# A graph network kernel: its edge lists taken in periods of three (two picked, one gathered) in place of five (four picked, one gathered)

## The chip, the cores and the metric

The kernel runs on one core of a Trainium2 chip. The metric is the device time of one execution in microseconds (us), the median of several runs. Before the change it is 6115.93 us (three runs, 6114.23 to 6117.9).

## The reference

The reference is a two-layer graph network on N = 12500 nodes of 128 features and E = 400000 edges, sorted by `dst`. What matters here, with `_layernorm` as usual:

```python
h = jnp.maximum(_layernorm(x, axis=-1), 0.0)
# layer 0: every edge takes the source's features, scaled by its types
alp = tbl[edge_type] + tbl[edge_type_with_halves_swapped]
msg = (h @ weight)[src] * alp
x = x + segment_sum(msg, dst, n) + bias
h = jnp.maximum(_layernorm(x, axis=-1), 0.0)
# layer 1: mean of edge_attr (96 wide) over the edges of each src node, then a small network
agg = scatter_mean(edge_attr, src, N)
h = concat(h, agg); h = relu(h @ W1 + b1) @ W2 + b2
h = h * sigmoid(h @ Wa + ba); x = x + relu(concat(x_normed, h) @ W3 + b3) @ W4 + b4
```

All is float32.

## The kernel before

**Lists.** The edges, in order of `dst`, are cut into NS = 125 lists of SB = 3200 edges, each 25 tiles of 128. One list covers about 100 nodes. The first part of the program prepares, the main part goes through the lists in order (`superblock`), and two things are summed for each list: in window B the edge attributes by source node (a second ordering of the edges, by source, in five groups), and in window A the messages by destination node.

**Two ways to the source features of window A.** In a list that is *gathered* (`staged`, remainder 4 of 5; 25 lists), GpSimd fetches the row of `h_d` of each edge in the preparation, one indirect DMA for each tile (L628), into an SBUF tile `stage`; SyncE stores it to `gat_d` (L524) and in the main part loads it back as five plain DMAs of 320 KB (`load_gat`). TensorE then only scatters: 25 products with one-hot matrices of W = 128 columns (L758). A list that is *picked* (remainders 0 to 3; 100 lists) has no rows in memory. Its edges are paired with those of the neighbour list and sorted by source, so that each tile of 128 edges needs a window of 384 or 512 rows of `h_d`. SyncE loads 25 windows (L569, 192 or 256 KB) and the row of relative sources (L553); VectorE builds one-hot matrices from them (L1465, L1470); TensorE multiplies (77 products, L741, `pick`), ScalarE takes the result out of PSUM (L1130), and TensorE scatters with one-hot matrices of W2 = 224 columns. The two lists of a pair share an accumulator that VectorE adds to `sla` at the end of a pair (`flush_a`); a gathered list has its own flush.

A product in float32 has two records in the profile, so 77 products are 154 records of L741.

**Window B.** For every list of either kind, GpSimd copies the list's indices (L636) and issues 25 indirect DMAs from `edge_attr_96` (L643) into `ring`, which holds one list in five groups of five tiles: `gathers` waits at group q until TensorE has read group q of the list before (`s_bmm`). TensorE reads a group in `window_b` (L725).

**The network** for the 100 nodes of list s - 3 is spread over the five groups of list s (L767 to L812).

**Preparation.** VectorE and ScalarE sort all lists twice, in merge stages (L1309 to L1320 and L1013, L1016); between the first sort and the merge of pairs, ScalarE's queue moves halves of lists between partitions (L953 to L956, `PAIRING`). Then 17 batches of up to 8 lists look up the factor `alp` of each edge in a table, with TensorE (L692, L700) and VectorE (L1426, L1432). GpSimd's gathers for the gathered lists run beside this, from the moment `h_d` is in memory. VectorE lets the main part begin (`s_run0`, L1450) when `alp` is there (`s_alp`, `s_ap`) and every staged group is stored (`s_stst[q]` at 16 x NST).

**Order.** Each engine has its own program, and all order is by semaphores. TensorE, VectorE and ScalarE have a loop over 10 lists (two periods) with the first 10 and the last 5 written out; SyncE's loop is over 5 lists, GpSimd's over 2. If any list's indices lie outside the windows the kernel was laid out for, a general path takes over; in this data it isn't taken.

Of the kernel before, what the change touches and what calls it, by code (L numbers as in the profile page):

```python
# [58 lines left out]
def gnn_program(nc, x, src, dst, edge_attr_96, edge_type_201, L0_gnn_weight, L0_gnn_alpha, L0_gnn_bias,  # L59
# [31 lines left out]
    NV = NS // Q  # L91
    NST, NPK = NV, 4 * NV
# [29 lines left out]
    with ctx:  # L122
# [67 lines left out]
        kept = sb("kept", [P, 2 * NS * J + 2 * NST * J + 2 * NPK * J])  # L190
# [25 lines left out]
        first_row = area[0:1, 27456:27456 + NPK * J].bitcast(i32)  # L216
# [242 lines left out]
        PAIRING = [(0, (0, 1), 0), (1, (0, 1), 1), (2, (2, 3), 0), (3, (2, 3), 1), (4, (2, 3), 1)]  # L459
# [17 lines left out]
        def _(sp):  # L477
# [14 lines left out]
            staged = lambda a: bass.AP(a.tensor, 4 * SB, [[J, P], [Q * SB, NST], [1, J]])  # L492
            sp.dma_start(three(src_st[:, :]), staged(src)).then_inc(s_srct, 16)
            with nc.allow_non_contiguous_dma(reason="one index per list"):
                for r in range(Q):
                    sp.dma_start(pair0_i[r:NS:Q, :], bass.AP(dst.tensor, (0, 0, 2, 2, 4)[r] * SB,
                                                              [[Q * SB, NV], [1, 1]])).then_inc(s_base, 16)
# [19 lines left out]
            sp.dma_start(three(dst_st_i), staged(dst)).then_inc(s_dstt, 16)  # L517
# [14 lines left out]
            sp.wait_ge(s_srtst, 16 * 18)  # L532
            picked = bass.AP(first_d, 0, [[0, 1], [Q * J, NV], [1, 4 * J]])
            sp.dma_start(first_row.rearrange("p (v j) -> p v j", v=NV), picked).then_inc(s_srtst, 16)
            sp.wait_ge(s_srtst, 16 * 19)


            HW5 = 16 * (4 * Q + 1)
            hw = lambda v, r: v * HW5 + 16 * Q * r

            def load_gat(v, q):
                sp.wait_ge(s_gmm, v * (8 * Q) + 2 * (3 * Q + q + 1) + 4)
                sp.nop(nofuse=True)
                sp.wait_ge(s_hw[q], hw(v, 4))
                sp.dma_start(hwin[q][:, 0:Q, :],
                             stage_v[ds(v, 1), q, :, :, :].rearrange("o p k f -> (o p) k f")).then_inc(s_hw[q], 16)
# [10 lines left out]
            def load_windows(v, r, q, first=False):  # L557
                if r == 0 and not first:
                    sp.wait_ge(s_amm, v * (Q * Q) + q + 1)
                elif not first:  # L560
                    sp.wait_ge(s_gmm, v * (8 * Q) + 2 * ((r - 1) * Q + q + 1) + 4)
# [3 lines left out]
                for k in range(Q):  # L565
                    at = sp.value_load(first_row[0:1, ds(v * (4 * J) + r * J + q * Q + k, 1)],
                                       min_val=0, max_val=NH - WIN4)
# [12 lines left out]
            load_five(0, first=True)  # L580
            with sp.Fori(1, NV) as v:
                load_five(v)
            for q in range(Q):
                sp.wait_ge(s_hw[q], NV * HW5)
# [5 lines left out]
        def _(gp):  # L590
# [27 lines left out]
            gp.wait_ge(s_srct, 16)  # L618
# [35 lines left out]
        def _(pe):  # L654
# [73 lines left out]

            HW5 = 16 * (4 * Q + 1)

            def pick(v, r, q):
                g = (v * 4 + r) * Q + q
                pe.wait_ge(s_hw[q], v * HW5 + 16 * Q * (r + 1))
# [12 lines left out]
            def scatter(s, q, par, r, v):  # L746

                if q == 0 and r in (0, 2, 4):
                    pe.wait_ge(s_aflush, v * 3 + r // 2 + 1)
                pe.wait_ge(s_ohd, Q * s + q + 1)  # L750
                if r == 4:
                    pe.wait_ge(s_hw[q], v * HW5 + HW5)
                else:
                    pe.wait_ge(s_gev, ((v * 4 + r) * Q + q) * 2 + 4)
                wide = W if r == 4 else W2
                for k in range(Q):
                    picked = hwin[q][:, k, :] if r == 4 else gsb[q % 2][:, k, :]
                    last = nc.tensor.matmul(SK[:, 0:wide], picked, ohd[par][:, k, 0:wide],  # L758
                                            start=r in (0, 2, 4) and q == 0 and k == 0,
                                            stop=r in (1, 3, 4) and q == Q - 1 and k == Q - 1)  # L760
# [55 lines left out]
            def superblock(s, i, v, with_net):  # L816
                r = i % Q
                for q in range(Q):
# [4 lines left out]
                    if r == 4:  # L823
# [7 lines left out]
                if r < 4:  # L831
# [60 lines left out]
        def _(act):  # L892
# [46 lines left out]
            for n, (k, lower, alone, at, b, keys, tags) in enumerate(STAGES):  # L939
# [3 lines left out]
                elif n == SORT_END[0][0]:  # L943
# [7 lines left out]
                    for r, lists, h in PAIRING:  # L951
                        for at_h, l in enumerate(lists):
                            act.dma_start(akey[0][r:NS:Q, at_h * HALF:(at_h + 1) * HALF],  # L953
                                          key[0][l:NS:Q, h * HALF:(h + 1) * HALF]).then_inc(s_pair, 16)
                            act.dma_start(tag[1][r:NS:Q, at_h * HALF:(at_h + 1) * HALF],
                                          tag[0][l:NS:Q, h * HALF:(h + 1) * HALF]).then_inc(s_pair, 16)  # L956
                    act.wait_ge(s_keyst, 16)
                    act.wait_ge(s_pair, 16 * 20)
# [4 lines left out]
                elif n == SORT_END[1][0]:  # L963
# [4 lines left out]
                    for h in range(4):  # L968
# [3 lines left out]
                        for r in range(4):  # L972
                            act.dma_start(srt[h][r:NPK:4, :], srt8[h][r:NS:Q, :]).then_inc(s_srtst, 16)
                    for h in range(J):
                        act.wait_ge(s_dt, h + 1)
                        nc.scalar.activation(dst_pk.rearrange("p (v r k) -> p v r k", r=4, k=J)[:, :, :, h],
                                             bank[h % 4][:, 0:NS].rearrange("p (v r) -> p v r", r=Q)[:, :, 0:4],
                                             ACT.Copy).then_inc(s_dtc, 1)
# [47 lines left out]
            def look(n):  # L1026
                half, l0, lists = BATCHES[n]
                names = (lo_n, hi_n, lo_ns, hi_ns) if half == 0 else srt
                for k in range(4):
                    for l in range(lists):  # L1030
                        row = l0 + l if half else (l0 + l) * Q + 4
# [4 lines left out]
            act.wait_ge(s_srtst, 16 * 18)  # L1036
# [65 lines left out]
            def frame(s, i, v, emit, carry=True, flushed=True):  # L1102

                r = i % 2
                if flushed:
                    act.wait_ge(s_bflush, s * Q + 2)
                    act.wait_ge(s_aflush, v * 3 + (0, 0, 1, 1, 2)[i % Q] + 1)
                    if i % Q in (1, 3):
                        act.wait_ge(s_carry, s - 1)
# [24 lines left out]
            def superblock(s, i, v, with_frame, with_net, with_y):  # L1134
                for q in range(Q):
# [6 lines left out]
                    if i % Q < 4:  # L1142
                        evict(s, v * 4 + i % Q, q)
# [41 lines left out]
            with act.Else():  # L1185
                for s in range(10):
                    superblock(s, s, s // Q, s > 0, s >= 3, s >= 4)
                with act.Fori(1, NS // 10) as u:
                    for i in range(10):
                        superblock(u * 10 + i, i, u * 2 + i // Q, True, True, True)  # L1190
                for s in range(NS - Q, NS):
                    superblock(s, s % 10, s // Q, True, True, True)
# [513 lines left out]
```

## Time and profile before

| | before |
|---|---|
| median of 3 runs | 6115.93 us |
| profiled execution: device time | 6112.85 us |
| profiled execution: span of the core | 6111.1 us |
| TensorE (PE) busy | 4633.7 us, 76% |
| VectorE (DVE) busy | 4374.7 us, 72% |
| ScalarE (ACT) busy | 1886.3 us, 31% |
| GpSimd (POOL) busy | 4042.5 us, 66% |
| 16 DMA engines | 1030.78 MB, mean 169 GB/s |

The span is that of the instructions; the device time is 1.75 us longer. In the views of the trace, PE is TensorE's matmuls, PEld its weight loads, DVE is VectorE, ACT ScalarE, POOL GpSimd, SPq the queue of SyncE. A time in square brackets in a timeline is the idle time before the instruction, with what ended it; "issue" is time in which the engine waited for nothing that the profile shows. L643 is line 643 of the kernel before.

### The profile page before, as it was taken

To read this page: it belongs to the slowest core of one execution; us is meant where nothing else is said; L and a number is where in the kernel's file an instruction comes from. 1 tells how busy PE (TensorE), PEld (TensorE's weight loads), DVE (VectorE), ACT (ScalarE), POOL (GpSimd) and SP (SyncE) were. 2 spreads that over 40 slices of the span, in tenths; PEclk is the share of its full clock that TensorE was granted. 3 is DMA by queue.
4 is the path that set the end of the run, shared out by engine and by line. 5 is a ranking of instruction groups with operands and counts; after the bars stand their busy time and mean duration, and the time that the engine had idled before them with its cause. 6 is when DMAs were issued, how large, how long until landed. Compare 5 with 4: busy or idle time off the path is not lost.

```text
span 6111.1 us, 122858 instructions
## 1 busy us (share of the span) xinstructions
PE 4633.7 (76%) x34429; PEld 4265.7 (70%) x34429; DVE 4374.7 (72%) x9761; ACT 1886.3 (31%) x4234; POOL 4042.5 (66%) x3897
## 2 busy tenths in 40 slices
PE   0000000039879999999999999999999999999998
PEld 0000000012329999999999999999999999999997
DVE  4999958964536677776767777677777767777774
ACT  3434313211112333333333333333333333333333
POOL 0688888840007777777777777777777777777773
PEclk9999999568979999999999999999999999999998
DMA  4222232232327777777777777777777777777773
GB/s 126 81 70 70 73 121 93 74 95 47 69 53 231 208 221 215 209 200 210 202 210 199 211 211 223 215 201 209 203 209 202 209 203 214 221 212 214 200 212 101
DMA packets 670486, 1030.78 MB, mean 169 GB/s; under 512 B 152542, under 2 KB 476636, under 8 KB 667651
## 3 DMA queue, kind: packets, MB, share of 16 engines
q1 hardware_dynamic: 493038, 773.86, 40.3%
q0 software_dynamic: 120000, 194.80, 15.3%
q10 hardware_dynamic: 56728, 53.73, 3.6%
q8 instruction: 304, 4.98, 0.3%
q14 instruction: 416, 3.41, 0.2%
HBM read 956.20 MB, written 63.21 MB: 167 GB/s over the span
## 4 chain that ended last, share of the span: by engine, by line
PE 70%; DVE 10%; issue 4%; ACT 3%; POOL 2%; ACTq 1%; DMA 1%; DVEq 0%; POOLq 0%
PE bank L741 27%; PE bank L758 16%; PE bank L725 10%; PE bank L692 4%; PE bank L700 3%; DVE area L1311 3%; PE bank L800 3%; POOL area L643 2%; PE bank L787 2%; DVE area L1310 1%; DVE area L1320 1%; DVE area L1318 1%; PE bank L780 1%; PE bank L779 1%; DVE area L1486 1%
## 5 line engine op out<-in xcount | busy, mean ns | idle before, releaser
L643 POOL DMA_INDIRECT area<-in_edge_attr,idx_b x3125 | 3072.7, 983 | 1110.4 <-issue 884.1
L1486 DVE TENSOR_SCALAR area<-bank,rel_t,alp_t 128x224 f32<-128x224 f32 (+1 forms) x3125 | 1301.0, 482 | 754.0 <-PE bank L758 746.8
L741 PE MATMUL bank<-area 128*128 128x128 f32 x15400 | 1823.2, 277 | 1.0 <-DMA area<-h_d 0.2
L741 PEld LDWEIGHTS bank<-area 128*128 128x128 f32 x15400 | 1774.4, 193 | 3.9 <-issue 3.4
L758 PE MATMUL bank<-area 128*128 128x224 f32 (+1 forms) x6250 | 1184.7, 337 | 0.0
L628 POOL DMA_INDIRECT area<-h_d,src_st x625 | 933.2, 1493 | 367.9 <-issue 190.2
L758 PEld LDWEIGHTS bank<-area 128*128 128x128 f32 x6250 | 1057.9, 191 | 5.9
L1465 DVE TENSOR_SCALAR area<-area,win_p 128x640 f32<-128x640 f32 (+1 forms) x1500 | 720.7, 535 | 249.7 <-PE bank L741 243.8
L725 PE MATMUL bank<-area 128*97 128x128 f32 x6250 | 798.5, 275 | 68.0 <-issue 44.8
L667 PE MATMUL bank<-ident,area 125*128 125x125 f32 x25 | 6.1, 414 | 1063.0 <-DVE area L1358 1062.6
L725 PEld LDWEIGHTS bank<-area 128*97 128x97 f32 x6250 | 726.0, 167 | 76.0 <-issue 70.5
L1130 ACT ACTIVATE area<-bank 128x384 f32<-128x384 f32 x1000 | 433.6, 436 | 1087.7 <-PE bank L741 1084.2
L667 PEld LDWEIGHTS bank<-ident,area 125*128 125x128 f32 x25 | 4.4, 182 | 1064.5 <-issue 1062.5
L1454 DVE TENSOR_TENSOR area<-bank,kept 128x640 f32<-128x640 f32 x625 | 510.5, 817 | 17.9 <-issue 15.5
L1013 ACT ACTIVATE area<-area 125x3200 f32<-125x3200 f32 x90 | 258.3, 2870 | 557.7 <-DVE area L1320 475.0
L636 POOL COPY idx_b<-kept 128x25 int32 (+1 forms) x125 | 30.8, 247 | 514.6 <-DVE area L1450 514.1
L1432 DVE SCALAR_TENSOR_TENSOR area<-area,low_p,bank 128x512 f32<-128x512 uint8 (+4 forms) x238 | 160.8, 688 | 197.9 <-PE bank L692 184.2
L1310 DVE TENSOR_TENSOR area<-area 125x1536 f32<-125x1536 f32 (+38 forms) x231 | 263.3, 1140 | 20.7 <-DMA area<-area 17.2
L692 PE MATMUL bank<-area,table 128*128 128x512 f32 (+4 forms) x476 | 220.9, 621 | 65.9 <-DVE area L1426 65.9
L1311 DVE TENSOR_TENSOR area<-area 125x1536 f32<-125x1536 f32 (+38 forms) x231 | 262.7, 1137 | 0.0
L692 PEld LDWEIGHTS bank<-area,table 128*128 128x128 f32 (+2 forms) x476 | 91.3, 198 | 195.7 <-issue 139.6
L1318 DVE COPY_PREDICATED area<-area 125x800 f32<-125x800 int32 (+35 forms) x126 | 200.5, 1591 | 20.1 <-ACT area L1013 19.6
(162 smaller groups left out, 4556.7 us busy)
## 6 DMA issues: line engine op xcount, KB each, us to landing
area<-h_d SPq DMA_DIRECT2D x2300, 192.0 KB
area<-rows_d SPq DMA_DIRECT2D x500, 320.0 KB
area<-h_d SPq DMA_DIRECT2D x200, 256.0 KB
area<-in_edge_attr,idx_b POOLq DMA_INDIRECT x3125
gat_d<-area SPq DMA_DIRECT2D x125, 320.0 KB, 2.4
area<-gat_d SPq DMA_DIRECT2D x125, 320.0 KB
area<-sorted ACTq DMA_DIRECT2D x400, 50.0 KB, 2.1
area<-h_d,src_st POOLq DMA_INDIRECT x625, 3.1
```

The source lines that it names most:

```text
L628: gp.indirect_dma_start(stage[:, j, :], None, h_d[:, :], bass.IndirectOffsetOnAxis(ap=src_st[:, n:n + 1], axis=0)).then_inc(s_stg[q], 16)
L643: gp.indirect_dma_start(ring[:, j, 0:FE], None, edge_attr_96[:, :], bass.IndirectOffsetOnAxis(ap=idx_b[b][:, j:j + 1], axis=0)).then_inc(s ...
L692: nc.tensor.matmul(bank[n_u % 4][0:used, 0:size], table[0:used, 0:used], ohl[0:used, at:at + size], start=True, stop=True).then_inc(s_u, 1)
L725: last = nc.tensor.matmul(BK[par][0:FC, 0:W], ring[:, j, 0:FC], ohb[par][:, k, :], start=k == 0, stop=k == Q - 1)
L741: last = nc.tensor.matmul(GB[half][:, kk * P:(kk + 1) * P], ohs[q % 2][:, at:at + P], hwin[q][:, at_win(q, k) + c, :], start=c == 0, stop= ...
L758: last = nc.tensor.matmul(SK[:, 0:wide], picked, ohd[par][:, k, 0:wide], start=r in (0, 2, 4) and q == 0 and k == 0, stop=r in (1, 3, 4) a ...
L1130: nc.scalar.activation(gsb[q % 2][:, k0:k1, :], GB[half][:, 0:(k1 - k0) * P].rearrange("p (k f) -> p k f", f=D), ACT.Copy).then_inc(s_gev, 1)
L1310: nc.vector.tensor_tensor(places(keys, 1 - b, at + start, dims), below, above, ALU.min)
L1311: last = nc.vector.tensor_tensor(places(keys, 1 - b, at + start + k, dims), below, above, ALU.max)
L1454: nc.vector.tensor_tensor(ohb[par], IO[:, 0:W].unsqueeze(1).to_broadcast([P, G, W]), rel_all[:, ds(s * J + q * Q, Q)].unsqueeze(2).to_broa ...
L1465: last = nc.vector.tensor_scalar(ohs[q % 2][:, at:at + (hi - lo) * P], tiles_at(lo, hi), win_p[:, c:c + 1], None, ALU.is_equal)
L1486: last = nc.vector.tensor_scalar(ohd[par][:, k, 0:wide], IO[:, 0:wide], rel_t[b][:, j:j + 1], alp_t[b][:, j:j + 1], ALU.is_equal, ALU.mult)
```

## The change

The pattern of lists becomes a string, `PAT = "PPS"`: two picked lists that make a pair, then one that is gathered. All that was written for five (`Q`) with remainder 4 is worked out from the string. The number of gathered lists goes from 25 to 41, that of picked lists from 100 to 84 (the last two of the 125 are a pair). Flushes of window A go from three for five lists to two for three. The loops of TensorE, VectorE and ScalarE go over BODY = 6 lists, 20 bodies where there were 12 and a half; SyncE's goes over 3. The batches of the lookup are 6 + 11 where they were 4 + 13. The pairing moves 12 pieces of up to 42 lists where it moved 20 pieces of 25. The general path changes in a few waits; it isn't taken.

The diff, cut to its core:

```diff
-    NV = NS // Q
-    NST, NPK = NV, 4 * NV
+    PAT = "PPS"
+    PER = len(PAT)
+    PICKED = [r for r in range(PER) if PAT[r] == "P"]
+    STAGED = [r for r in range(PER) if PAT[r] == "S"]
+    NPP, NSP = len(PICKED), len(STAGED)
+    UNITS = NPP // 2 + NSP
+    times = lambda r: len(range(r, NS, PER))
+    NPK, NST = sum(times(r) for r in PICKED), sum(times(r) for r in STAGED)
+    HEAD = [PAT[r] == "S" or MINE[r] % 2 == 0 for r in range(PER)]
+    BODY = PER * (1 + PER % 2)
...
-        PAIRING = [(0, (0, 1), 0), (1, (0, 1), 1), (2, (2, 3), 0), (3, (2, 3), 1), (4, (2, 3), 1)]
+        PAIRING = []
+        for r in range(PER):
+            at = r if PAT[r] == "P" else r - 1
+            at -= MINE[at] % 2
+            PAIRING.append((r, (at, at + 1), 1 if PAT[r] == "S" else r - at))
...
-            def load_five(v, first=False):
-                for r in range(4):
+            def load_period(v, lists=PER, first=False):
+                for r in range(lists):
                     for q in range(Q):
-                        load_row(v * Q + r, v * 4 + r, q, first=first and r == 0)
-                        load_windows(v, r, q, first=first and r == 0)
-                for q in range(Q):
-                    load_gat(v, q)
+                        if PAT[r] == "P":
+                            load_row(v * PER + r, v * NPP + MINE[r], q, first=first and r == 0)
+                            load_windows(v, r, q, first=first and r == 0)
+                        else:
+                            load_gat(v, r, q)
...
-                for s in range(10):
-                    superblock(s, s, s // Q, s >= 3)
-                with pe.Fori(1, NS // 10) as u:
-                    for i in range(10):
-                        superblock(u * 10 + i, i, u * 2 + i // Q, True)
-                for s in range(NS - Q, NS):
-                    superblock(s, s % 10, s // Q, True)
+                for s in range(BODY):
+                    superblock(s, s, s // PER, s >= 3)
+                with pe.Fori(1, NS // BODY) as u:
+                    for i in range(BODY):
+                        superblock(u * BODY + i, i, u * (BODY // PER) + i // PER, True)
+                for s in range(NS - NS % BODY, NS):
+                    superblock(s, s % BODY, s // PER, True)
...
-                    if i % Q < 4:
-                        onehot_src(v * 4 + i % Q, q)
+                    if PAT[i % PER] == "P":
+                        onehot_src(v * NPP + MINE[i % PER], q)
...
-                        if i % Q in (0, 2, 4):
-                            flush_a(s - 1, (i - 1) % 10)
+                        if HEAD[i % PER]:
+                            flush_a(s - 1, (i - 1) % BODY)
```

## Rows read from the trace of the kernel before

**Rows 1.** Busy time by engine in the staging, lookup and main stretches, from the windows view.

```profile
core 0: us, PE busy (x) PEld busy (x) DVE busy (x) ACT busy (x) POOL busy (x), PEclk, DMA share, GB/s
184.00:1308.00 1124.00, 12.30 (x50) 8.91 (x50) 1006.03 (x851) 362.68 (x472) 933.19 (x625) 0.90 0.28 83
1327.00:1800.00 473.00, 425.06 (x952) 134.66 (x952) 221.72 (x272) 62.23 (x119) 0.00 (x0) 0.89 0.25 54
1823.00:6037.00 4214.00, 4139.23 (x33139) 4075.29 (x33140) 3010.06 (x8303) 1367.30 (x3430) 3103.26 (x3249) 0.99 0.74 210
```

**Rows 2.** Chain that ended last, 3100 to 3400 us: start, length, what.

```profile
3152.51 3.60 PE bank L741 x32
...
3214.64 3.60 PE bank L741 x32
...
3251.84 3.60 PE bank L741 x32
...
3326.26 3.60 PE bank L741 x32
...
3380.86 3.60 PE bank L741 x32
```

**Rows 3.** Waits of GpSimd and TensorE: total us, times, longest.

```profile
POOL area L643 <- issue: 884.1, 2891, 0.5
...
POOL area L643 <- PE bank L725: 162.4, 160, 2.9
...
PE bank L725 <- issue: 44.8, 10, 4.9
```

**Rows 4.** The same gathers during four picked lists and during a gathered one.

```profile
L643 POOL DMA_INDIRECT area<-in_edge_attr,idx_b x112 | 110.5, 987 | 36.4 <-issue 32.3 <-POOL idx_b L636 2.6 <-PE bank L725 1.5
...
L643 POOL DMA_INDIRECT area<-in_edge_attr,idx_b x15 | 14.4, 959 | 6.2 <-issue 3.7 <-PE bank L725 2.5
```

**Rows 5.** Staging gathers by line (source view), and the stretch 1100 to 1308 us.

```profile
L628 POOL DMA_INDIRECT area<-h_d,src_st x625: 940/1397/6827, 184.5 to 1307.0; - x157
...
1100.00:1308.00 208.00, 6.23 (x25) 4.53 (x25) 181.55 (x178) 40.32 (x140) 169.19 (x128) 0.50 0.30 88
```

**Rows 6.** Timeline 1263 to 1302 us: gathers under long, no and short VectorE instructions.

```profile
1263.18 1.54 POOL L628 DMA_INDIRECT area<-h_d,src_st  x1 [0.30 <-issue]
1263.82 1.80 DVE L1311 TENSOR_TENSOR area<-area 125x1584 f32<-125x1584 f32 x1
...
1283.58 0.94 POOL L628 DMA_INDIRECT area<-h_d,src_st  x1 [0.30 <-issue]
...
1298.01 1.01 POOL L628 DMA_INDIRECT area<-h_d,src_st  x1 [0.30 <-issue]
1298.24 0.69 DVE L1310 TENSOR_TENSOR area<-area 125x510 f32<-125x510 f32 x1
```

**Rows 7.** VectorE's instructions in the lookup stretch, by form.

```profile
L1432 DVE SCALAR_TENSOR_TENSOR area<-area,low_p,bank 128x512 f32<-128x512 uint8 x180 | 134.3, 747 | 163.0 <-PE bank L692 150.0
L1426 DVE TENSOR_SCALAR area<-area,low_p 128x3200 f32<-128x3200 uint8 x30 | 56.5, 1882 | 30.6 <-DMA area<-sorted 29.1 <-DMA area<-hi_ns 1.5
```

**Rows 8.** Timeline: the last staged store, the start of the main part.

```profile
1309.88 0.33 SPq L524 DMA_DIRECT2D gat_d<-area  x1
...
1820.63 0.08 DVE L1448 MEMSET area<- 128x25 f32 x1 [0.31 <-issue]
...
1823.12 0.97 POOL L643 DMA_INDIRECT area<-in_edge_attr,idx_b  x1 [0.88 <-POOL idx_b L636]
```

**Rows 9.** Timeline: the last gather, and TensorE's end of the last list.

```profile
6035.45 0.95 POOL L643 DMA_INDIRECT area<-in_edge_attr,idx_b  x1 [0.30 <-issue]
...
6051.17 1.30 PE L758 MATMUL bank<-area 128*128 128x128 f32 x10
```

**Rows 10.** DMA issues of the page: count, size, median us to landing.

```profile
gat_d<-area SPq DMA_DIRECT2D x125, 320.0 KB, 2.4
```

**Rows 11.** VectorE's one wait for the pairing, from the waits of 839 to 900 us.

```profile
DVE area L1309 <- DMA area<-area: 56.8, 1, 56.8
```

More of the change, by code:

```diff
@@ L85, in gnn_program @@
     EPS = 1e-5
-    NV = NS // Q
-    NST, NPK = NV, 4 * NV
+    PAT = "PPS"
[6 more added lines that the diff above has]
+    NPK, NST = sum(times(r) for r in PICKED), sum(times(r) for r in STAGED)
+    MINE = [(PICKED if PAT[r] == "P" else STAGED).index(r) for r in range(PER)]
+    HEAD = [PAT[r] == "S" or MINE[r] % 2 == 0 for r in range(PER)]
+    BEFORE = [sum(PAT[x] == "S" or MINE[x] % 2 == 1 for x in range(r)) for r in range(PER)]
+    RUNS = [(r, len(PAT[r:].split("S")[0])) for r in PICKED if r == 0 or PAT[r - 1] == "S"]
+    BODY = PER * (1 + PER % 2)
+    assert NPP % 2 == 0 and PAT[:NS % PER].count("P") % 2 == 0 and BODY >= 5
     HALF = SB // 2
@@ L456, in places @@
             return bass.AP(area, bases[b] + start, [[NA, NS]] + dims)
-        PAIRING = [(0, (0, 1), 0), (1, (0, 1), 1), (2, (2, 3), 0), (3, (2, 3), 1), (4, (2, 3), 1)]
+        PAIRING = []
[3 more added lines that the diff above has]
+            PAIRING.append((r, (at, at + 1), 1 if PAT[r] == "S" else r - at))
+        upto = lambda l, r: l + PER * (times(r) - 1) + 1
+        N_SRTST = 2 + 4 * NPP
+        HW = [16 * sum(Q if c == "P" else 1 for c in PAT[:r]) for r in range(PER)]
+        HW_PER = 16 * (NPP * Q + NSP)
         def packed(dims):
@@ L491, in _ @@
             three = lambda t: t.rearrange("p (s j) -> p s j", j=J)
-            staged = lambda a: bass.AP(a.tensor, 4 * SB, [[J, P], [Q * SB, NST], [1, J]])
-            sp.dma_start(three(src_st[:, :]), staged(src)).then_inc(s_srct, 16)
+            staged = lambda a, r: bass.AP(a.tensor, r * SB, [[J, P], [PER * SB, times(r)], [1, J]])
+            for r in STAGED:
+                sp.dma_start(three(src_st[:, :])[:, MINE[r]:NST:NSP, :], staged(src, r)).then_inc(s_srct, 16)
             with nc.allow_non_contiguous_dma(reason="one index per list"):
-                for r in range(Q):
-                    sp.dma_start(pair0_i[r:NS:Q, :], bass.AP(dst.tensor, (0, 0, 2, 2, 4)[r] * SB,
-                                                              [[Q * SB, NV], [1, 1]])).then_inc(s_base, 16)
+                for r in range(PER):
+                    first = r if HEAD[r] else r - 1
+                    sp.dma_start(pair0_i[r:NS:PER, :], bass.AP(dst.tensor, first * SB, [[PER * SB, times(r)], [1, 1]])
+                                 ).then_inc(s_base, 16)
             sp.wait_ge(s_swap, 48)
@@ L516, in _ @@
                 sp.dma_start(fb[2 * T:E], fa[2 * T:E]).then_inc(s_lhst, 16)
-            sp.dma_start(three(dst_st_i), staged(dst)).then_inc(s_dstt, 16)
+            for r in STAGED:
+                sp.dma_start(three(dst_st_i)[:, MINE[r]:NST:NSP, :], staged(dst, r)).then_inc(s_dstt, 16)
             stage_v = gat_d.rearrange("(i q p k) f -> i q p k f", q=Q, k=Q, p=P)
@@ L557, in load_windows @@
             def load_windows(v, r, q, first=False):
-                if r == 0 and not first:
-                    sp.wait_ge(s_amm, v * (Q * Q) + q + 1)
+                if PAT[r - 1] == "S" and not first:
+                    sp.wait_ge(s_amm, v * (PER * Q) + r * Q + q + 1)
                 elif not first:
-                    sp.wait_ge(s_gmm, v * (8 * Q) + 2 * ((r - 1) * Q + q + 1) + 4)
+                    sp.wait_ge(s_gmm, v * (NPP * Q * 2) + 2 * ((MINE[r] - 1) * Q + q + 1) + 4)
                 if not first:
@@ L617, in _ @@
             gp.wait_ge(s_hst, 16 * 7)
[L618 removed]
+            gp.wait_ge(s_srct, 16 * NSP)
             gp.nop(nofuse=True)
@@ L971, in _ @@
                         act.wait_ge(s_part8, h + 1)
-                        for r in range(4):
-                            act.dma_start(srt[h][r:NPK:4, :], srt8[h][r:NS:Q, :]).then_inc(s_srtst, 16)
+                        for r in PICKED:
+                            act.dma_start(srt[h][MINE[r]:NPK:NPP, :], srt8[h][r:NS:PER, :]).then_inc(s_srtst, 16)
                     for h in range(J):
                         act.wait_ge(s_dt, h + 1)
-                        nc.scalar.activation(dst_pk.rearrange("p (v r k) -> p v r k", r=4, k=J)[:, :, :, h],
-                                             bank[h % 4][:, 0:NS].rearrange("p (v r) -> p v r", r=Q)[:, :, 0:4],
-                                             ACT.Copy).then_inc(s_dtc, 1)
+                        for r, run in RUNS:
+                            last = nc.scalar.activation(
+                                bass.AP(kept, k1 + MINE[r] * J + h, [[KEPT, P], [NPP * J, times(r)], [J, run]]),
+                                bass.AP(bank[h % 4], r, [[512, P], [PER, times(r)], [1, run]]), ACT.Copy)
+                        last.then_inc(s_dtc, 1)
                     act.wait_ge(s_deal, 16 * G)
@@ L1030, in look @@
                     for l in range(lists):
-                        row = l0 + l if half else (l0 + l) * Q + 4
+                        row = l0 + l if half else (l0 + l) // NSP * PER + STAGED[(l0 + l) % NSP]
                         act.dma_start(look8[n % 2][k][16 * l:16 * l + 16, :],
@@ L1106, in frame @@
                     act.wait_ge(s_bflush, s * Q + 2)
-                    act.wait_ge(s_aflush, v * 3 + (0, 0, 1, 1, 2)[i % Q] + 1)
-                    if i % Q in (1, 3):
+                    act.wait_ge(s_aflush, v * UNITS + BEFORE[i % PER] + 1)
+                    if not HEAD[i % PER]:
                         act.wait_ge(s_carry, s - 1)
@@ L1185, in _ @@
             with act.Else():
[L1186 to L1192, printed above, removed]
+                for s in range(BODY):
+                    superblock(s, s, s // PER, s > 0, s >= 3, s >= 4)
+                with act.Fori(1, NS // BODY) as u:
+                    for i in range(BODY):
+                        superblock(u * BODY + i, i, u * (BODY // PER) + i // PER, True, True, True)
+                for s in range(NS - NS % BODY, NS):
+                    superblock(s, s % BODY, s // PER, True, True, True)
                 for s in range(NS, NS + 3):
-                    frame(s, s % 10, s // Q, True, carry=s < NS + 2, flushed=s == NS)
+                    frame(s, s % BODY, s // PER, True, carry=s < NS + 2, flushed=s == NS)
                     store_y(s - 4)
```

149 lines of the change are left out of this document (76 added, 73 removed).

## The prediction

> **What bounds the kernel now.** I read the busy times by stretch first [rows 1]. The program has three: staging and sorting to about 1308 us, where VectorE is busy 1006 of 1124 us; the lookups to about 1823 us, bound by TensorE (425 of 473 us) with VectorE at 222 and GpSimd at nothing; and the main part, 4214 us, 69% of the span, where TensorE is busy 4139 us, 98%. So the main part is TensorE's, and the chain of waits says so too: its pieces there are picks one behind the other [rows 2].
>
> The second look is at who is next. GpSimd shows only 3103 us of busy time in the main part, 74% [rows 1], but that isn't its load. Between two gathers it always sits 0.306 us "for issue" (884.1 us in 2891 times, [rows 3]), a fixed part of issuing the next one. Taken together, its time in the main part from the first gather at 1823.1 to the end of the last at 6036.4 [rows 8, 9] is 4213.3 us, and of that only the wait for TensorE can be given up: 162.4 us in 160 times [rows 3], less the 0.305 us that each would have cost anyway (48.8), that is 113.6. GpSimd therefore needs 4099.7 us of 4213.3 for the edge attributes of 125 lists, 97.3%, or 32.8 us a list. This is the number that the change runs into: every list, picked or gathered, needs it.
>
> Third, the start of the main part. The last staged gather is issued at 1307 us, 514 us ahead of the main part's release [rows 5, 8]. That is the cover under which more gathered lists can be staged.
>
> **The change part by part.** *TensorE, lists.* In the chain the same pick (first of the last group, 32 records) returns after 37.20 us in a picked list (3214.64 to 3251.84). Over a gathered list it takes 54.60 us (3326.26 to 3380.86), so a gathered list costs 17.4 us. Where the loop turns over it takes 62.13 us (3152.51 to 3214.64), so a turn costs 7.5 us, of which 4.5 are the stall "issue", of which there are ten before [rows 2, 3]. Sixteen lists change kind: 16 x (37.2 - 17.4) = 317 us less. The loop turns back 18 times in place of 10: 8 x 7.5 = 60 us more. TensorE's need falls by 257 us: by this sum from 100 x 37.2 + 25 x 17.4 + 10 x 7.5 = 4230 (the trace has 4220 from its first window to the end of the last list, near enough, as the first lists carry no network) to 3974.
>
> *GpSimd in the main part* keeps its 125 x 25 gathers. They last 987 ns beside picked lists and 959 beside a gathered one [rows 4], because VectorE works less there; 16 x 25 x 0.028 = 11 us less. Its need becomes 4099.7 - 11 = 4089 us, and now it, not TensorE (3974), sets the main part. In one body of six lists that is 196 us for GpSimd against 4 x 37.2 + 2 x 17.4 + 7.5 = 191 for TensorE: the margin is thin, but the ring lets GpSimd be most of a list ahead. After two picked lists and a turn TensorE is 2 x (37.2 - 32.8) + 7.5 = 16 us behind GpSimd, and the ring allows it about 32.8 - 6.6 (its own group) - 4 (landing and the window) = 22. So GpSimd should hardly stop; I put 3 us for stops. Main part: 4213.3 to 4092, 121 us less. The end behind the last gather stays: TensorE ends the last list 16 us after GpSimd [rows 9]; with a pair last it is behind by one group's landing and 2 x 37.2 - 2 x 32.8 = 9, about the same.
>
> *VectorE, ScalarE, SyncE in the main part* lose work: no one-hot matrices, window loads or row loads for 16 lists, against five plain loads for each. VectorE is busy 71% there [rows 1]; all this is hidden under GpSimd's and TensorE's time and costs and brings nothing. SyncE's waits keep their order: the gathered list's load waits for the picks of the list before, the next pair's for the scatter; 17 us or more lie between that and their use.
>
> *Staging.* 400 more gathers (16 x 25) come on GpSimd behind the 1307.0 us at which the last one starts now [rows 5]. Their pace is the question. Before, 625 took 1123 us: 1.80 each; in the last 208 us, 128: 1.63 [rows 5]. With VectorE idle a gather takes 0.94 + 0.30 = 1.25 us; under instructions of 1.8 us one gather passes for each, 1.54 + 0.30; under 0.69 us ones it takes 1.01 + 0.30 [rows 6]. The lookups have VectorE busy 47% of the time, with twelve instructions of 0.75 us and two of 1.88 in a batch of 473 / 17 = 27.8 us [rows 1, 7]. No row shows a gather beside them. The bounds are 1.25 (nothing in the way) and 1.63 (as among the sorts). The nearest rows are the short instructions: I count 0.9 us lost at each of the two long ones, (27.8 - 1.8) / 1.25 = 20.8 gathers a batch or 1.34 us each, and 0.04 us more for the short ones: 1.38. 400 x 1.38 = 552, last gather at 1859. From there to the main part: 2.9 us to the store (1307.0 to 1309.88), 2.7 for it with SyncE's wait [rows 10], and 2.5 from VectorE's memsets to the first gather (1820.63 to 1823.12) [rows 8]: 1867. Release is now by staging and not by `alp`, 44 us later than 1823. At 1.25 staging would be covered entirely (0), at 1.63 it costs 1307 + 652 + 8 - 1823 = 144 us.
>
> Of the VectorE instructions in the lookups, the Trainium skill ("SBUF — State Buffer", section "Who interferes with whom") says that one with at most one SBUF input, outside the two-port modes, doesn't contend with GpSimd, and that tensor_scalar can enter those modes. By it the 0.75 us instructions, with one input in PSUM, would cost a gather nothing and only the 1.88 us ones would; the sum would be 400 x 0.04 = 16 us less. Nothing here rests on it, and no row of before shows these instructions beside a gather.
>
> *The rest of the preparation.* The number of batches stays 17. The pairing has 12 DMAs in place of 20, for the same bytes; VectorE waits 56.8 us for it [rows 11], and if that went with the number of DMAs its sorts would come 23 us forward. That is now covered by staging, which would only see VectorE's long instructions end sooner: 23 x (1 - 1.38 / 1.63) = 4 us at most, left out.
>
> **Sum.** 6112.85 (profiled execution) + 44 (release) - 121 (main part) = 6036 us. The median of the runs shown is 3 us above the profiled execution, so 6039 for the median, 1.3% less.
>
> **The rivals.**
> *A: forecast.* GpSimd bounds the main part, staging outlasts the lookups. With the pace of staging between 1.3 and 1.5 it is 6007 to 6087.
> *B: GpSimd isn't a bound*, for instance if the 0.3 us between gathers shrank when it is the late one. Then TensorE's 257 us come through: 6116 + 44 - 257 = 5903. Against it: the 0.30 us stand in every row, waiting or not [rows 3, 6].
> *C: staging is hidden in full* (pace 1.29 or less, that of the main part's gathers, 0.987 + 0.306, [rows 3, 4]): release 8 us late or less, 5995 to 6003. For it: in the main part VectorE is busier than in the lookups. Against: its instructions are shorter there.
> *D: staging at the pace of the sorts.* The gathers go on being held up by VectorE as before. At 1.63, +144 - 121: 6139; at 1.80, 1307 + 720 + 8 - 1823 = 212, 6207. It turns into a loss from a pace of (1823 + 121 - 8 - 1307) / 400 = 1.57 us. Against it: VectorE is idle half of that stretch and the long instructions are two in a batch.
> *E: the thin margin fails.* TensorE and GpSimd each wait for the other in turn within the body of six, because a turn costs more than 7.5 us (the loop is shorter, and VectorE and ScalarE turn with it) or the ring covers less than 22. At 0.5 us a list, half of the gain in the main part goes: 6116 + 44 - 121 + 62 = 6101; from 0.6 us a list ((121 - 44) / 125) nothing is left of it. For it: TensorE already waits for "issue" and GpSimd for TensorE by turns before [rows 3]. Against it: before, the two were as near (4230 against 4100), and nearly all of GpSimd's surplus showed as waits, not as time lost to both.
>
> **How the numbers follow.** A 0.55, C 0.14, B 0.06, E 0.15 (0.08 still faster, 0.03 the same, 0.04 slower), D 0.10 (0.08 slower, 0.02 the same). Faster 0.55 + 0.14 + 0.06 + 0.08 = 0.83; same (within 0.2%, about what a measurement of this kernel can tell) 0.05; slower 0.12. The predicted time is A's, 6039. The range goes from C to the nearer part of E: 5993 to 6097; it leaves out B, D and the far end of E, about 0.2. A's own range is 6007 to 6087.
>
> **What would show it in the profile after.** GpSimd's waits for TensorE (162 us before) should be near their floor, and TensorE should wait for the DMA of the edge attributes some 100 us in total, above all in gathered lists; a picked list should still be 37.2 us where nothing holds it; 18 stalls "issue" of 4.5 us. The last L628 at about 1859 us, the first L643 at about 1867, the last about 4090 later. The forecast is wrong if L643's first start lies beyond 1950 (D) or if the main part is shorter than 4050 (B) or longer than 4130 (E).

## The result

The changed kernel takes 6056.17 us (median of four runs, 6049.33 to 6059.35) where the kernel before takes 6115.65 in the same comparison. The ratio is 0.9901, with a 95% interval of 0.9884 to 0.9918: 1.0% faster. Forecast were 6039 us and a range of 5993 to 6097. The profiled execution of the changed kernel took 6058.12 us, its span 6056.4.

The windows view of the kernel after, for the stretches of staging, of what lies between its old end and its new one, and of the main part (columns as in [rows 1]):

```profile
core 0: us, PE busy (x) PEld busy (x) DVE busy (x) ACT busy (x) POOL busy (x), PEclk, DMA share, GB/s
184.00:1308.00 1124.00, 5.66 (x25) 4.44 (x25) 994.21 (x830) 353.17 (x438) 933.31 (x625) 0.90 0.27 83
1308.00:1860.00 552.00, 437.75 (x1004) 143.20 (x1004) 254.63 (x309) 76.70 (x179) 430.02 (x401) 0.83 0.53 148
1867.00:5984.00 4117.00, 3884.71 (x30704) 3803.77 (x30705) 2842.63 (x7967) 1306.05 (x3280) 3087.67 (x3249) 0.97 0.69 195
```

The first 1308 us hold the same 625 staging gathers as before. Then GpSimd goes on staging through the lookups, where it stood idle [rows 1], and 401 instructions fill 552 us. In the main part TensorE is busy 94%, not 98%, while GpSimd is busy 3088 us, 15 less than before, in a stretch 97 us shorter.

Waits of GpSimd and TensorE after (total us, times, longest), to be read against [rows 3]:

```profile
POOL area L672 <- issue: 904.4, 2967, 0.3
...
POOL area L672 <- POOL idx_b L665: 81.2, 94, 0.9
POOL area L672 <- PE bank L754: 36.8, 64, 0.9
...
PE bank L754 <- DMA area<-in_edge_attr,idx_b: 207.2, 82, 30.3
```

L672 is the gather of edge attributes (L643 before), L657 the staging gather (L628), L754 window B (L725), L768 the pick (L741), L785 the scatter (L758). GpSimd waited 162.4 us for TensorE before and waits 36.8 now, and all of that would have passed anyway. Each list begins with a copy of its indices (L665), and its first gather starts 0.86 us behind the copy: 94 of the 125 first gathers are put down to the copy (81.2 / 94 = 0.86), the other 31 to TensorE, with no longer a wait. 31 x 0.86 + 33 x 0.305 = 36.8. In the changed kernel GpSimd never stops for TensorE. TensorE, which waited 23 us for the edge attributes before, waits 207, of which 30 are the start; about 100 were forecast. Stalls "issue", of which 18 were forecast, are only two, with 5.0 us: TensorE does stand 3.5 to 5.1 us at each of the 18 turns, but at 17 of them the wait is put down to the edge attributes or to VectorE, which came last. The roles have changed. A timeline of TensorE from the end of a gathered list, over the turn behind it (at 3061.57) and three further lists, shows where it waits:

```profile
3054.25 1.30 PE L754 MATMUL bank<-area 128*97 128x128 f32 x10 [1.19 <-DMA area<-in_edge_attr,idx_b]
...
3061.57 2.45 PE L754 MATMUL bank<-area 128*97 128x128 f32 x10 [4.34 <-DMA area<-in_edge_attr,idx_b]
3063.81 4.22 PE L768 MATMUL bank<-area 128*128 128x128 f32 x32
...
3092.91 3.76 PE L768 MATMUL bank<-area 128*128 128x128 f32 x32
...
3130.12 3.76 PE L768 MATMUL bank<-area 128*128 128x128 f32 x32
...
3159.41 1.55 PE L754 MATMUL bank<-area 128*97 128x128 f32 x10 [3.51 <-DMA area<-in_edge_attr,idx_b]
3160.75 5.20 PE L768 MATMUL bank<-area 128*128 128x128 f32 x32
...
3191.43 3.76 PE L768 MATMUL bank<-area 128*128 128x128 f32 x32
```

A picked list is still 37.2 us (3092.91 to 3130.12). Three lists take 3191.43 - 3092.91 = 98.5 us, GpSimd's 3 x 32.8, where TensorE alone would need 91.8. The rest is waiting for rows of edge attributes at the end of the gathered list, where TensorE is quickest, and a slower first pick behind the wait: 5.20 us in place of 3.76, at a granted clock of 0.72 (3161 to 3166 us; 1.00 before the 3.51 us of idle time and again from 3166).

Staging gathers by line, and the two places where GpSimd's main part begins and ends:

```profile
L657 POOL DMA_INDIRECT area<-h_d,src_st x1025: 940/1019/6809, 184.5 to 1859.9; - x171
```

```profile
1859.89 0.94 POOL L657 DMA_INDIRECT area<-h_d,src_st  x1 [0.30 <-issue]
1862.56 0.33 SPq L551 DMA_DIRECT2D gat_d<-area  x1
1864.87 0.08 DVE L1479 MEMSET area<- 128x25 f32 x1 [19.04 <-DMA gat_d<-area]
...
1867.36 0.98 POOL L672 DMA_INDIRECT area<-in_edge_attr,idx_b  x1 [0.88 <-POOL idx_b L665]
```

```profile
5976.02 1.11 POOL L672 DMA_INDIRECT area<-in_edge_attr,idx_b  x1 [0.30 <-issue]
```

The last staging gather starts at 1859.9 us (forecast: 1859), the first gather of edge attributes at 1867.4 (forecast: 1867), and VectorE's memset had waited 19.04 us for the last store to `gat_d`: release is by staging. From first to last, GpSimd's main part is 4109.8 us where it was 4213.3 [rows 8, 9].

### The profile page after: what moved, and what is told of

Read it like the earlier page. It is cut to its first block, busy times and chain, and to the rows that moved or that the text cites. A ratio compares the mean times of both kernels' runs of the same rounds, so it can differ in the third digit from the quotient of the medians.

```text
span 6056.4 us, 115008 instructions
## 1 busy us (share of the span) xinstructions
PE 4377.3 (72%) x31965; PEld 3992.7 (66%) x31965; DVE 4202.3 (69%) x9401; ACT 1820.1 (30%) x4074; POOL 4457.9 (74%) x4297
## 4 chain that ended last, share of the span: by engine, by line
POOL 43%; PE 33%; issue 16%; DMA 4%; SPq 2%; DVE 1%; ACT 1%; POOLq 0%; DVEq 0%; ACTq 0%
POOL area L657 23%; POOL area L672 20%; PE bank L768 14%; PE bank L785 7%; PE bank L754 6%; DMA area<-in_edge_attr,idx_b 3%; PE bank L814 1%; PE bank L827 1%; SPq L518 1%; DMA hi_n<-area 1%; PE bank L807 1%; PE bank L806 1%; DVE area L1517 1%; SPq L508 0%; PE bank L834 0%
## 5 line engine op out<-in xcount | busy, mean ns | idle before, releaser
L672 POOL DMA_INDIRECT area<-in_edge_attr,idx_b x3125 | 3058.1, 979 | 1022.5 <-issue 904.4
L1517 DVE TENSOR_SCALAR area<-bank,rel_t,alp_t 128x224 f32<-128x224 f32 (+1 forms) x3125 | 1261.2, 469 | 783.5 <-PE bank L785 778.5
L657 POOL DMA_INDIRECT area<-h_d,src_st x1025 | 1364.2, 1331 | 489.9 <-issue 312.1
L768 PE MATMUL bank<-area 128*128 128x128 f32 x12936 | 1559.9, 280 | 1.1 <-DMA area<-h_d 1.1
L768 PEld LDWEIGHTS bank<-area 128*128 128x128 f32 x12936 | 1522.7, 197 | 1.4 <-DMA area<-h_d 1.3
L785 PE MATMUL bank<-area 128*128 128x224 f32 (+1 forms) x6250 | 1127.5, 328 | 0.0
L785 PEld LDWEIGHTS bank<-area 128*128 128x128 f32 x6250 | 1011.4, 192 | 5.0
L754 PE MATMUL bank<-area 128*97 128x128 f32 x6250 | 831.8, 282 | 233.0 <-DMA area<-in_edge_attr,idx_b 207.2
L754 PEld LDWEIGHTS bank<-area 128*97 128x97 f32 x6250 | 747.2, 171 | 255.9 <-DMA area<-in_edge_attr,idx_b 142.9
L1496 DVE TENSOR_SCALAR area<-area,win_p 128x640 f32<-128x640 f32 (+1 forms) x1260 | 604.9, 535 | 143.9 <-PE bank L768 134.3
L1159 ACT ACTIVATE area<-bank 128x384 f32<-128x384 f32 x840 | 366.9, 437 | 1078.1 <-PE bank L768 1070.7
L1338 DVE TENSOR_TENSOR area<-area 125x800 f32<-125x800 f32 (+35 forms) x126 | 150.8, 1197 | 88.0 <-DMA area<-area 84.8
```

The lines of the kernel that those rows point to most:

```text
L657: gp.indirect_dma_start(stage[:, j, :], None, h_d[:, :], bass.IndirectOffsetOnAxis(ap=src_st[:, n:n + 1], axis=0)).then_inc(s_stg[q], 16)
L672: gp.indirect_dma_start(ring[:, j, 0:FE], None, edge_attr_96[:, :], bass.IndirectOffsetOnAxis(ap=idx_b[b][:, j:j + 1], axis=0)).then_inc(s ...
L754: last = nc.tensor.matmul(BK[par][0:FC, 0:W], ring[:, j, 0:FC], ohb[par][:, k, :], start=k == 0, stop=k == Q - 1)
L768: last = nc.tensor.matmul(GB[half][:, kk * P:(kk + 1) * P], ohs[q % 2][:, at:at + P], hwin[q][:, at_win(q, k) + c, :], start=c == 0, stop= ...
L1159: nc.scalar.activation(gsb[q % 2][:, k0:k1, :], GB[half][:, 0:(k1 - k0) * P].rearrange("p (k f) -> p k f", f=D), ACT.Copy).then_inc(s_gev, 1)
L1496: last = nc.vector.tensor_scalar(ohs[q % 2][:, at:at + (hi - lo) * P], tiles_at(lo, hi), win_p[:, c:c + 1], None, ALU.is_equal)
```

## The experiments

All ratios are to the kernel before, run beside it on the same chip.

**e1_more_staging: the cost of staging alone.** The kernel before, with 16 more lists gathered and stored.

```diff
-            with sp.Fori(0, NST) as i:
+            with sp.Fori(0, NST + 16) as i:
...
-            for i in range(NST):
+            for i in range(NST + 16):
...
-                        n = i * J + j
+                        n = i % NST * J + j
```

> The kernel before, with 16 further lists gathered and stored in the preparation, behind the 25, as the changed kernel does; nothing reads them, and the main part is as before. This is the cost of staging alone. Forecast's theory (staging sets the release of the main part): the first gather of edge attributes moves from 1823 to about 1867 us, and the time is 44 us above the kernel before, 6160. Rival (staging is hidden): 1823 and 6116.

Measured: 6160.26 us, ratio 1.0078 (1.0062 to 1.0095), against 6117.69: 42.6 us more. The source view of its gathers of edge attributes:

```profile
L643 POOL DMA_INDIRECT area<-in_edge_attr,idx_b x3125: 938/944/1558, 1867.2 to 6079.0; - x196
```

They begin at 1867.2 in place of 1823.1. The release term of the sum is shown, place and size. What the changed kernel gives for it follows: 6160 - 6056 = 104 us come back in the main part and its end (the main part is 4213.3 - 4109.8 = 103.5 us shorter).

**e2_after_24_gathers and e3_before_24_gathers: who bounds the main part.** One gather of 25 is left out in each list, in the changed kernel and in the one before.

```diff
-                    for k in range(Q):
+                    for k in range(Q if q < Q - 1 else Q - 1):
                         j = q * Q + k
                         gp.indirect_dma_start(ring[:, j, 0:FE], None, edge_attr_96[:, :],
...
-                pe.wait_ge(s_gath[q], s * (16 * Q) + 16 * Q)
+                pe.wait_ge(s_gath[q], (s + 1) * (16 * (Q if q < Q - 1 else Q - 1)))
```

> The changed kernel with 24 in place of 25 gathers of edge attributes for each list; the last tile of each list is left as it was in SBUF, so the sums of the edge attributes leave out one tile in 25. TensorE's work is unchanged. Theory that GpSimd bounds the main part: GpSimd's need falls by 125 x 1.28 = 160 us to about 3932, TensorE's 3972 becomes the bound, and the time falls by some 120 to 158 us, to 5900 to 5935. Rival (TensorE and its loop turns bound it, GpSimd only waits by turns): less than 30 us, above 6025.

> The control to the run before it: the kernel before with the same 24 gathers a list (one tile in 25 of the edge attributes is left out). Theory: TensorE bounds its main part, GpSimd's load can fall without effect: 6116 less at most 15 us. Rival (GpSimd already held the kernel before up): 50 us less or more.

Measured: 5923.59 us, ratio 0.9687 (0.9671 to 0.9703), for the changed kernel, 133 us below its 6056; and 6104.12, ratio 0.9982 (0.9972 to 0.9992), for the kernel before, 14 us below its 6117.69. The same load taken from GpSimd is worth ten times as much after the change as before it. The waits of the changed kernel with 24 gathers:

```profile
PE bank L754 <- issue: 75.1, 16, 5.3
...
PE bank L754 <- DMA area<-in_edge_attr,idx_b: 53.4, 12, 34.1
```

TensorE's stalls at the turns show as such again, 16 of the 18 with 75.1 us, and its waits for edge attributes fall from 207.2 to 53.4 us, of which 34.1 are the start. In the control, GpSimd's wait for TensorE grows from 162.4 to 315.3 us: there it had the time.

**e4_body12: do the turns count?** `BODY = 4 * PER` in place of `PER * (1 + PER % 2)`.

> The changed kernel with loop bodies of 12 lists in place of 6 for TensorE, VectorE and ScalarE: 9 turns less, so 9 x 7.5 = 68 us less for TensorE. Theory (GpSimd bounds the main part): no gain beyond GpSimd's own stops of 17 us, 6040 to 6056. Rival (the thin margin: turns are paid by both): about 68 us less, 5990.

Measured: 6053.60 us, ratio 0.9903 (0.9887 to 0.9920), the changed kernel's own 0.9901. The loop runs over `Fori(1, NS // BODY)`, nine rounds, and so goes back 8 times in place of 18: ten turns less, not nine as the expectation counted. They bring nothing that can be measured. TensorE stands as long as before, only put down differently: 222.9 us for the edge attributes in place of 207.2, and 1.9 in place of 18.7 for VectorE (L1527):

```profile
PE bank L754 <- DMA area<-in_edge_attr,idx_b: 222.9, 86, 26.1
```

**e9_period5_body20: what a turn costs where TensorE is the bound.** The pattern PPPPS in the new code, with bodies of 20 lists: five rounds of the loop, so 4 turns in place of 10 (the expectation counted 5).

```diff
-    PAT = "PPS"
+    PAT = "PPPPS"
...
-    BODY = PER * (1 + PER % 2)
+    BODY = 4 * PER
```

> The pattern PPPPS, which is the kernel before in all but how it is written, with bodies of 20 lists: 5 turns in place of 10. Its main part is bound by TensorE, so every turn should count: 5 x 7.5 = 38 us less than before, 6079. Rival (a turn is hidden, or costs only its 4.5 us stall): 6117 or 6095.

Measured: 6079.27 us, ratio 0.9940 (0.9924 to 0.9957), against 6114.81: 35.5 us less for six turns, 5.9 each, with an interval of 26 to 46 us. In the profiles the main part is 38.8 us shorter (4174.5 in place of 4213.3), 6.5 each. The trace of the kernel before says the same: from the last group of one list to that of the next it takes 37.7 us where a turn lies between (ten times, the mean) and 31.3 at the same place of the pattern without one, so 6.4. The 7.5 of the prediction was one turn out of ten, and dearer than the mean. With e4 this shows that a turn is paid only where TensorE sets the pace.

**e5_split_pairing: a transfer that became slower.** The prediction had VectorE's wait for the pairing at 56.8 us [rows 11], or 23 less. It is 84.8 after. Four of the twelve DMAs move 41 lists. In ScalarE's queue they are the last four, and the last two of them take it far longer than the rest (the eight of 42 lists take 0.9 to 2.9 us each):

```profile
859.43 1.85 ACTq L980 DMA_DIRECT2D area<-area  x1
861.31 2.46 ACTq L982 DMA_DIRECT2D area<-area  x1
863.80 9.51 ACTq L980 DMA_DIRECT2D area<-area  x1
873.34 14.50 ACTq L982 DMA_DIRECT2D area<-area  x1
```

```profile
927.39 1.36 DVE L1338 TENSOR_TENSOR area<-area 125x1152 f32<-125x1152 f32 x1 [84.84 <-DMA area<-area]
```

The experiment splits the four DMAs of 41 lists into 32 and 9:

```diff
+                            for a, n in ((0, times(r)),) if times(r) != 41 else ((0, 32), (32, 9)):
+                                lo, hi = a * PER, (a + n - 1) * PER + 1
-                            act.dma_start(akey[0][r:NS:PER, at_h * HALF:(at_h + 1) * HALF],
-                                          key[0][l:upto(l, r):PER, h * HALF:(h + 1) * HALF]).then_inc(s_pair, 16)
+                                act.dma_start(akey[0][r + lo:r + hi:PER, at_h * HALF:(at_h + 1) * HALF],
+                                              key[0][l + lo:l + hi:PER, h * HALF:(h + 1) * HALF]).then_inc(s_pair, 16)
```

> The changed kernel, with the four pairing DMAs that move 41 lists (a prime number of partitions; the last two hold ScalarE's queue for 9.5 and 14.5 us) each split into 32 and 9. Theory (41 partitions go through few DMA engines): VectorE's wait for the pairing falls from 84.8 to between 50 and 60 us and the lookups end some 28 us sooner, about 1818; the time stays within 6 us of the changed kernel, since staging sets the release, at about 1860 to 1867. Rival (the preparation's path through the sorts sets it): 25 us less.

Measured: 6059.01 us, ratio 0.9902 (0.9885 to 0.9918): no change, as expected. VectorE's wait, however, and the start of TensorE's transposes behind the lookups:

```profile
DVE area L1340 <- DMA area<-area: 37.0, 1, 37.0
```

```profile
L739 PEld LDWEIGHTS bank<-ident,area x25: 180/183/230, 1788.5 to 1793.3; 84*128 84x128 f32 x25
```

The wait falls to 37.0 us, further than the 50 to 60 expected, and the transposes start at 1788.5 where they started at 1839.1 in the changed kernel. All 50 us go into VectorE's wait for staging, 69.3 us in place of 19.0. The number of pieces is not the cause: 16 here keep VectorE waiting less than the 20 of the kernel before (56.8 us). That 41, a prime, is the cause follows the Trainium skill ("DMA: Bandwidth & Descriptors", section "Why a DMA increments its semaphore by 16 and not by 1"): a transfer is spread over the largest number of engines up to 16 that divides its first dimension, so 41 go through one engine, 42 through 14 and 32 through 16. The runs agree with it but show only that splitting takes the wait away, not which engines moved the data.

**e6_period8, e7_period11, e8_period8_body24: the balance between the two.** Other patterns of the same code. With 25 gathered lists TensorE is the bound and with 41 GpSimd; staging is hidden while it ends before the lookups do. With bodies of 24 the loop turns 3 times, ten fewer than 13 (the expectation counted 4 and nine).

> The changed kernel with the pattern PPPPSPPS: 31 gathered lists, 94 picked, 13 turns of the loops. Staging would end at 1307 + 150 x 1.38 = 1514, so the lookups release the main part again, later than 1823 by the pairing's 32 DMAs, at about 1838. TensorE needs 94 x 37.2 + 31 x 17.4 + 13 x 7.5 = 4134, GpSimd about 4095: TensorE bounds the main part by a little. 6116 + 15 - 96 = 6035. If GpSimd weren't the bound of the changed kernel, it should be slower than that one, not faster.

> The pattern PPPPSPPSPPS: 33 gathered lists, 92 picked, bodies of 22 lists with 3 turns. TensorE needs 4020, GpSimd about 4095, so GpSimd bounds the main part, as in the changed kernel, at about 4100 to 4110; staging ends at 1583 and doesn't count; the lookups end later than 1823 by the pairing's 44 DMAs, at about 1855. 6056 - 12 = 6044, as against 6056 for the changed kernel. If TensorE's need counted, 46 us more than the changed kernel.

> The pattern PPPPSPPS with bodies of 24 lists: 4 turns in place of 13. The run with 13 turns took 5977 us; its main part was 4131 us from first to last gather, TensorE's need 4134, and TensorE stood 11 times at a turn. Theory (TensorE bounds that one, and a turn costs 7.5 us): TensorE's need falls by 9 x 7.5 = 68 to 4066, GpSimd's 4095 takes over, so 20 to 35 us less: about 5950. Rival (turns don't count there either, as in the changed kernel with bodies of 12): 5977, within 6.

Measured:

| pattern, bodies of | gathered | first and last gather of edge attributes | main part | time | ratio (95%) |
|---|---|---|---|---|---|
| PPPPS, 10 (before) | 25 | 1823.1, 6035.4 | 4213 | 6116 | 1 |
| PPS, 6 (after) | 41 | 1867.4, 5976.0 | 4110 | 6056 | 0.9901 (0.9884 to 0.9918) |
| PPPPSPPSPPS, 22 | 33 | 1855.6, 5970.5 | 4116 | 6058 | 0.9896 (0.9879 to 0.9912) |
| PPPPSPPS, 8 | 31 | 1769.5, 5899.7 | 4131 | 5977 | 0.9772 (0.9756 to 0.9788) |
| PPPPSPPS, 24 | 31 | 1771.7, 5895.1 | 4124 | 5968 | 0.9758 (0.9742 to 0.9774) |

With period 11, release came at 1855.6 us where 1855 was expected, but not for the reason given: VectorE's wait for the pairing is 51.5 us, shorter than the 56.8 before. Of the 32 us of delay 13 are its wait for `in_dst` at the start (52.3 in place of 38.9 us); the rest was not traced, so this hit is luck. The main part is 4116 us where 4100 to 4110 were expected: GpSimd bounds it although TensorE's sum is 4020. At 6058 it is 14 above the number expected and as fast as the changed kernel, with eight gathered lists fewer.

With period 8 the expectation missed by 58 us: the main part starts at 1769.5 and not at 1838, 68 earlier, and is 4131 where the sum of the expectation implied 4213 - 96 = 4117. Two things had been overlooked in the release. 31 and 94 lists are 4 and 12 batches of up to eight, one less than the 17 of 25 and 100, or of 41 and 84; the lookups have 448 records of the product on the table where they had 476. And its pairing, 32 DMAs of 15 or 16 lists, is quicker, not slower (56.8 us before):

```profile
DVE area L1338 <- DMA area<-area: 41.0, 1, 41.0
```

By the prediction's 27.8 us for a batch, the two make 44 of the 54 us by which release comes before that of the kernel before. The granted clock in the lookups was 0.96 where it was 0.91 before; how much that gives was not separated.

With bodies of 24 in place of 8, ten turns fewer, TensorE's stalls "issue" go from 51.5 us to 4.4, yet the time falls by 9 us and not by 20 to 35. The two versions ran on different chips and the intervals of their ratios overlap, so even the 9 us are not clear of noise, and the rival's "within 6" is nearer than the theory's 20. That GpSimd has taken over is seen in its waits:

```profile
POOL area L672 <- PE bank L754: 38.0, 79, 0.9
```

25 of the 79 are first gathers of a list (100 of the 125 are put down to the copy), and 25 x 0.86 + 54 x 0.305 = 38.0: it never stops, and all of its 4124.3 us are its need, 29 above what I had put. 5968 us is the fastest version of this study that takes in every edge, 2.4% below the kernel before and 1.4% below the change by the ratios.

## Why the prediction was right

*Release (+44).* Measured 1867.4 - 1823.1 = 44.3 us, and 42.6 us of time in e1. The pace of staging through the lookups was 372 gathers in the 515 us from 1330 to 1845, 1.38 us each, the number forecast. Its make-up was not quite that of the prediction. The timeline in the changed kernel's lookups:

```profile
1529.57 3.58 DVE L1463 SCALAR_TENSOR_TENSOR area<-area,low_p,bank 128x512 f32<-128x512 uint8 x5 [0.38 <-PE bank L721]
...
1530.60 0.94 POOL L657 DMA_INDIRECT area<-h_d,src_st  x1 [0.30 <-issue]
...
1531.85 0.94 POOL L657 DMA_INDIRECT area<-h_d,src_st  x1 [0.31 <-issue]
...
1533.06 1.89 DVE L1457 TENSOR_SCALAR area<-area,low_p 128x3200 f32<-128x3200 uint8 x1
1533.09 1.98 POOL L657 DMA_INDIRECT area<-h_d,src_st  x1 [0.30 <-issue]
...
1542.87 2.22 POOL L657 DMA_INDIRECT area<-h_d,src_st  x1 [0.30 <-issue]
1543.08 1.88 DVE L1457 TENSOR_SCALAR area<-area,low_p 128x3200 f32<-128x3200 uint8 x1
```

Beside VectorE's 0.75 us instructions with an input in PSUM the gather takes its bare 0.94 us; at the 1.88 us one it takes 1.98 and 2.22, that is 1.04 and 1.28 more. I had put 0.04 a gather for the short ones and 0.9 for each long one. Over the whole stretch the 34 long ones cost 44 us, 1.3 each and 14 in all more than I had put, and three other VectorE instructions of 3.4 us cost 7; the short ones cost less than 1 where I had 15. That the pace came out at 1.38 is luck in part: the errors cancel. The rule of the Trainium skill weighed in the prediction ("SBUF — State Buffer", "Who interferes with whom") was right about these two kinds of instruction: the gather stays at 0.94 us beside the short one and is held up by `tensor_scalar`. But the 16 us that it would have taken off were spent at the long ones.

*GpSimd's need (4089).* It is 4109.8, the whole main part: 21 us more, the largest error of the sum. The need of the kernel before was worked out too small. I took 0.305 us as what would have passed anyway at each of its 160 waits for TensorE. But of the 125 first gathers only 74 are put down to the copy of the indices:

```profile
POOL area L643 <- POOL idx_b L636: 63.9, 74, 0.9
```

So 51 of the 160 are first gathers too, where 0.86 us pass anyway. That makes 51 x 0.86 + 109 x 0.305 = 77 us in place of 48.8, leaves 85 us that could be given up in place of 113.6, and gives a need of 4128 in place of 4099.7, 98.0% of the main part. From there the sum would have come to 4117. The other half of the term held: the gather's mean went from 983 to 979 ns, 12 us in all where 11 were put. That GpSimd is the bound is shown by e2 against e3, and by e4.

*Stops (3 us).* There are none. GpSimd's 64 waits for TensorE are no longer than they would be without it, with bodies of six as with bodies of twelve (56 waits with 34.3 us in e4: 31 x 0.86 + 25 x 0.305 = 34.3). Nothing of rival E came, and the ring held.

*End (unchanged, 16 us).* TensorE finishes the last list at 5997.6, 20.5 us behind GpSimd's end at 5977.1, in place of 16.

Together: 21 - 3 + 4 = 22 us, and 6036 + 22 = 6058, the profiled execution. The medians differ less, 6056 against 6039. Of the 77 us forecast, 59 came.

*TensorE's need (3974)* held: with GpSimd's load taken away in e2, the main part is 3971 us. By the mean turn of 6.4 us the sum for the kernel before would be 4219, where the trace has 4220 and the prediction 4230.

*Rival B* (TensorE's 257 us come through, 5903) is excluded by the time, 6056, and e2 shows why: TensorE's pace comes through (3971 us from first to last gather) only when GpSimd's load is taken away. *C* was wrong in the changed kernel and is what the period of 8 has. *D*, staging at the pace of the sorts, would have been e1 at 6260 or more. *The pairing* was wrong in sign: 28 us longer, not up to 23 shorter. It cost nothing only because staging covered it; e5 shows that 50 us saved in the preparation bring nothing there.

## What to carry to other kernels

The engine that is busy 74% by the profile can need 98% of the time: count what it waits for that could be given up, and take everything else, gaps included, as its load. Of a wait for another engine only that part can be given up which exceeds the wait at the same place when nothing holds it; that place matters (0.86 us behind the copy, 0.305 elsewhere). When work moves off the bound, the gain ends where the next engine's load lies (here 104 of 257 us). From 31 gathered lists to 41 the main part hardly changes (4131, 4124, 4116, 4110 us), so what is left is the start of it. With 41 lists it comes 44 us later than with 25, because staging outlasts the lookups. That 31 beat 33 by 81 us, though staging is hidden in both, comes from an earlier end of the lookups, with a batch less and a quicker pairing, and not from the balance. A loop's turn, a slower transfer or a gather count only on the path that sets the time, so the turn and the gather were worth little or nothing in one kernel and their full price in another.

## What the runs showed of the hardware

- An indirect gather of 128 rows costs GpSimd 0.94 us when nothing lengthens it, and 0.305 us pass between two, in all eleven kernels; behind a copy that writes its indices it is 0.86 us. VectorE's instructions of 1.88 us with both sides in SBUF lengthened one to 1.98 and 2.22 us, those of 0.75 us with an input in PSUM not at all.
- A loop turn cost TensorE 6.4 us (the mean of ten before the change; 6.5 by the main part of e9, 7.5 in the one of the chain), of which 4.5 are the visible stall. The rest is slower products behind it: in the chain before a pick of 5.40 us in place of 3.60. TensorE's granted clock, at its upper level (2.4 GHz) in front of the turn, was at the lower one (1.2 GHz, 0.50) when work came again after 4.69 us of idle time, and back at 1.00 some 8 us later (columns as in [rows 1]):

```profile
3181.70:3184.00 2.30, 2.26 (x11) 2.26 (x12) 2.30 (x7) 1.63 (x6) 1.69 (x3) 0.50 0.65 166
3184.00:3189.40 5.40, 5.40 (x33) 5.40 (x33) 2.65 (x7) 0.49 (x1) 4.18 (x5) 0.64 0.81 232
3189.40:3195.00 5.60, 5.60 (x49) 5.32 (x48) 3.83 (x13) 2.96 (x6) 3.82 (x6) 1.00 0.84 249
```

- Of four DMAs between partitions that move 41 lists each, two held the queue for 9.5 and 14.5 us, and the whole pairing kept VectorE waiting 84.8 us; with the four in pieces of 32 and 9 the wait was 37.0.
